# Dense block's normalisation moved into the attention's last batch; the expert ring's first six loads moved under the shared down product

## What was changed

Both dense blocks lose their `layer_norm` block. VectorE normalises batches 0 to 6 in half-round 8 of the attention's last batch, and batch 7 behind its residual; ScalarE takes the roots, TensorE the transposes and ScalarE the copies into `xnT` at the end of the same block. `wg` and `wu` are loaded there too, once the last key and value products are done; `wu` lies where the key and value weights were. Layer 1's small biases are loaded at the dense block's start. The ring lies where the up product's tiles were, and in layer 0 its first six loads are issued when the last up product is done. The diff, cut to its core:

```diff
-        xn = env.acc if with_rows else sb("ln_xn", [S, B, D])
+        xn = sb("ln_xn", [S, B, D])
         pT = [cx.enter_context(nc.psum_tensor(env.name(f"ln_pT{n}"), [P, DC, S], F32)) for n in range(2)]
         stats_done, var_done, std_done, rstd_done = sem("stats_done"), sem("var_done"), sem("std_done"), sem("rstd_done")
-        xn_done, turned, copied, env.rows_out = sem("xn_done"), sem("turned"), sem("copied"), sem("rows_out")
+        xn_done, turned, copied = sem("xn_done"), sem("turned"), sem("copied")
...
-                if with_rows:
-                    for t in range(B):
-                        sp.wait_ge(xn_done, t + 1)
-                        sp.dma_start(env.xn_rows[t * S:(t + 1) * S, :], xn[:, t, :]).then_inc(env.rows_out, 16)
...
-        wk = [sb(f"wk{part}", [P, DC, D], F32R) for part in ("_high", "_low")]
-        wv = [sb(f"wv{part}", [P, DC, D], F32R) for part in ("_high", "_low")]
-        wo = sb("wo", [P, DC, D])
+        wk, wv = env.wide_first[0:2], env.wide_first[2:4]
+        wo, qT, first_values, aoT, *last_probs = env.wide_later
...
-        ctx = [sb(f"ctx{part}", [P, DC, SK], F32R) for part in ("_high", "_low")]
+        ctx = env.mid_first
...
+                sp.wait_ge(piece_mm, B * NPIECE)
+                sp.dma_start(env.wg, env.gate_w).then_inc(env.gate_in, 16)
+                sp.dma_start(env.wu[:, :, :], env.w_up).then_inc(env.up_in, 16)
+                for t in range(B):
+                    sp.wait_ge(xn_done, t + 1)
+                    sp.dma_start(env.xn_rows[t * S:(t + 1) * S, :], xn[:, t, :]).then_inc(env.rows_out, 16)
...
+                pe.wait_ge(exp_done, B * (2 * H))
+                for t in range(B):
+                    pe.wait_ge(xn_done, t + 1)
+                    if t >= HPC:
+                        pe.wait_ge(xn_copied, t - HPC + 1)
+                    for c in range(DC):
+                        last = pe.transpose(ps[t % HPC][:, c * S:(c + 1) * S], xn[:, t, c * P:(c + 1) * P], ident[0:S, 0:S])
+                    last.then_inc(xn_turned, 1)
...
+                def layer_norm_of(t0, t1):
+
+                    part = 1 if t0 else 0
+                    dve.wait_ge(res_done, t1 + 1)
+                    for t in range(t0, t1):
+                        dve.bn_stats(stats[:, t, :], x[:, t, :]).then_inc(stats_done, 1)
+                    for t in range(t0, t1):
+                        dve.wait_ge(stats_done, t + 1)
+                        dve.bn_aggr(mv[:, t, :], stats[:, t, :]).then_inc(var_done, 1)
+                    dve.wait_ge(var_done, t1 + part)
+                    dve.tensor_scalar(stats[:, t0:t1, 0], mv[:, t0:t1, 1], EPS, None, ALU.add).then_inc(var_done, 1)
+                    dve.wait_ge(std_done, part + 1)
+                    dve.reciprocal(rstd[:, t0:t1], std[:, t0:t1]).then_inc(rstd_done, 1)
+                    dve.wait_ge(rstd_done, part + 1)
+                    for t in range(t0, t1):
+                        dve.tensor_scalar(xn[:, t, :], x[:, t, :], mv[:, t, 0:1], rstd[:, t:t + 1],
+                                          ALU.subtract, ALU.mult).then_inc(xn_done, 1)
...
+                        if h == NHALF and not left:
+                            layer_norm_of(0, B - 1)
...
                 over_batches(body)
+                layer_norm_of(B - 1, B)
...
+                def roots(t0, t1, part):
+                    act.wait_ge(var_done, t1 + part + 1)
+                    act.activation(std[:, t0:t1], stats[:, t0:t1, 0], ACT.Sqrt).then_inc(std_done, 1)
+                roots(0, B - 1, 0)
+                for t in range(B):
+                    if t == 3:
+                        roots(B - 1, B, 1)
+                    act.wait_ge(xn_turned, t + 1)
+                    act.activation(xnT[:, :, t * S:(t + 1) * S],
+                                   ps[t % HPC][:, 0:DC * S].rearrange("p (c q) -> p c q", c=DC), ACT.Copy).then_inc(xn_copied, 1)
...
-        wg, hT = sb("wg", [P, DC, EX]), sb("hT", [P, FC, T])
-        wu = sb("wu", [P, DC, UPW])
-
-        wd = [sb("wd", [P, 8, D]), wu[:, 0:2, :].rearrange("p c (m n) -> p (c m) n", n=D)]
+        hT = sb("hT", [P, FC, T])
+
+        wd = [sb("wd", [P, 8, D]), env.wu[:, 0:2, :].rearrange("p c (m n) -> p (c m) n", n=D)]
...
-        layer_norm(nc, env, True, [(wg[:, :, :], gate_w, gate_in), (wu[:, :, :], w_up, up_in)] + (
-            [] if swiglu else [(b1[:, :], b_up, up_in), (gb[:, :], gate_b.broadcast_to([P, E]), small_in),
-                               (rowb[:, :], b_down.broadcast_to([P, D]), small_in)]))
+        gate_in, up_in, small_in = env.gate_in, env.up_in, sem("small_in")
...
-        xs = [sb(f"xs{part}", [P, DC, T], F32R) for part in ("_high", "_low")]
-        ws = [[sb(f"ws{n}{part}", [P, DC, NM, P], F32R) for part in ("_high", "_low")] for n in range(2)]
+        xs, ws = env.xs, [env.ws[0:2], [env.ws[2], sb("ws1_low", [P, DC, NM, P], F32R)]]
...
+                if not swiglu:
+                    sp.dma_start(b1[:, :], b_up).then_inc(up_in, 16)
+                    sp.dma_start(gb[:, :], gate_b.broadcast_to([P, E])).then_inc(small_in, 16)
+                    sp.dma_start(rowb[:, :], b_down.broadcast_to([P, D])).then_inc(small_in, 16)
...
+                if swiglu:
+
+                    sp.wait_ge(up_mm, NP_)
+                    for n in range(RING):
+                        sp.dma_start(env.ring[:, n, :, :], env.w_expert[n]).then_inc(env.ring_in[n], 16)
...
-        ring = sb("ring", [P, RING, DC + FI, D])
+        ring = env.ring
...
-                for n in range(RING):
-                    load(n, n)
...
+            env.mid_first = first("left", *[([P, DC, SK], F32R)] * 2)
+
+            weights = [([P, DC, D], F32R)] * 4
+            attends = first("right", *weights, ([P, DC, D], F32), ([P, DC, T], F32), ([P, KC, D], F32),
+                            ([P, DC, S], F32), *[([S, SK], F32)] * 2)
+            env.wide_first, env.wide_later = attends[0:4], attends[4:]
+            NM = 2 if layer == 0 else 1
+            env.wu, *rest = first("right", ([P, DC, 2048], F32), *[([P, DC, T], F32R)] * 2, *[([P, DC, NM, P], F32R)] * 3,
+                                 ([P, G, EX - 1 if layer == 0 else EX], F32R))
+            env.xs, env.ws, env.chosen_r = rest[0:2], rest[2:5], rest[5]
...
+                    env.ring = right.enter_context(nc.sbuf_tensor(f"ring{layer}", [P, RING, DC + I0 // P, D], F32, side="right"))
+                    env.ring_in = [semaphore(f"ring_in{n}") for n in range(RING)]
+                    attend(layer)
+                    routing_tables(layer, held_here)
+                    dense_and_route(nc, env, layer, *dense_args)
+                experts()
+                combine(nc, env, layer)
```

More of the change, by code:

```diff
@@ L55, with layer_norm @@
     pass
-def layer_norm(nc, env, with_rows, loads, inputs=None):
+def layer_norm(nc, env, loads, inputs=None):
     with ExitStack() as cx:
@@ L158, in attention @@
         x, xnT, ident = env.x, env.xnT, env.ident
-        wk = [sb(f"wk{part}", [P, DC, D], F32R) for part in ("_high", "_low")]
-        wv = [sb(f"wv{part}", [P, DC, D], F32R) for part in ("_high", "_low")]
-        wo = sb("wo", [P, DC, D])
+        wk, wv = env.wide_first[0:2], env.wide_first[2:4]
+        wo, qT, first_values, aoT, *last_probs = env.wide_later
         bq, bk, bv = sb("bq", [P, DC]), sb("bk", [P, DC]), sb("bv", [P, DC])
-        qT = sb("qT", [P, DC, T])
         q_done = sem("q_done")
-        ctx = [sb(f"ctx{part}", [P, DC, SK], F32R) for part in ("_high", "_low")]
+        ctx = env.mid_first
         SPLIT = ((0, 256), (256, 512), (512, SK))
@@ L179, in attention @@
             first_in = env.semaphore("first_in")
-            layer_norm(nc, env, False, (
+            layer_norm(nc, env, (
                 (wq[:, :, :], w_q, wq_in), (bq[:, :], b_q, wq_in), (wk_raw[:, :, :], w_k, kv_in[0]),
@@ L259, in attention @@
         kT = [sb(f"kT{part}", [P, DC, SK], F32R) for part in ("_high", "_low")]
-        v = [sb(f"v{p}", [P, KC, D]) for p in range(2)]
+        v = [first_values, sb("v1", [P, KC, D])]
         qb = [[sb(f"qb{p}{part}", [P, DC, S], F32R) for part in ("_high", "_low")] for p in range(2)]
-        probs = [sb(f"probs{n}", [S, SK]) for n in range(2 * HPC)]
+        probs = [sb(f"probs{n}", [S, SK]) for n in range(2 * HPC - 2)] + last_probs
         pTs = sb("pTs", [P, 2, HPC, KC, S])
-        aoT = sb("aoT", [P, DC, S])
         NG = H // HPC
@@ L288, in attention @@
         passed = sem("passed")
+        xn, stats, mv, std, rstd = env.xn, env.ln_stats, env.ln_mean_var, env.ln_std, env.ln_rstd
+        stats_done, var_done, std_done, rstd_done = sem("stats_done"), sem("var_done"), sem("std_done"), sem("rstd_done")
+        xn_done, xn_turned, xn_copied = sem("xn_done"), sem("xn_turned"), sem("xn_copied")
         NHALF = 2 * NG
@@ L759, in _, with dense_and_route @@
                 over_batches(body)
-def dense_and_route(nc, env, layer, E, K, gate_w, gate_b, w_up, b_up, w_down, b_down):
```

(61 more changed lines are left out.)

## What the kernel has to compute

```python
    x = x + jnp.tanh(g_xattn[0]) * _L0_xattn_ref(_layernorm(x, axis=-1), ctx_1024, ctx_1024, mask_Bx1xSxS2_ik0, ...)
    x = x + jnp.tanh(g_ffn[0]) * _L0_ffn_ref(_layernorm(x, axis=-1), ...)
    x = x + jnp.tanh(g_xattn[1]) * _L1_xattn_ref(_layernorm(x, axis=-1), ctx_1024, ...)
    x = x + jnp.tanh(g_ffn[1]) * _L1_ffn_ref(_layernorm(x, axis=-1), ...)
```

## The kernel as it stood

| | before |
|---|---|
| median of 3 runs | 2332.31 us |
| profiled execution | 2332.47 us, span 2330.7 us |
| PE busy | 2126.0 us (91%) |
| DVE busy | 1274.6 us (55%) |
| ACT busy | 1019.2 us (44%) |
| POOL busy | 545.9 us (23%) |
| DMA | 293.08 MB, mean 126 GB/s |

### Profiler output for the unedited kernel

One profiled execution on the slowest core, in us unless ns is written; L12 is line 12 of the kernel. 1 busy time (PEld: TensorE's weight loads), 2 busy tenths in 40 slices (PEclk: granted clock), 3 DMA queues, 4 the chain that ended last, 5 costly groups with the idle time before them and its releaser, 6 DMA issues. The chain is left out here.

```text
span 2330.7 us, 39613 instructions
## 1 busy us (share of the span) xinstructions
PE 2126.0 (91%) x13354; PEld 1512.5 (65%) x13355; DVE 1274.6 (55%) x2788; ACT 1019.2 (44%) x2362; POOL 545.9 (23%) x544
## 2 busy tenths in 40 slices
PE   6999999987996999999579999999889979999995
PEld 3777777766943444444257777777678437777773
DVE  4677777765731222222256777777540127777775
ACT  2566666653210111111135666666533016665663
POOL 3000000001573455555330000000024002233221
PEclk9999999996998999999889999999779989999997
DMA  7000000003018999999430000000032046666552
GB/s 276 27 32 32 32 32 32 7 1 141 1 29 291 334 317 350 341 308 284 101 127 27 27 27 27 27 27 2 1 142 68 5 163 229 249 228 231 197 184 70
DMA packets 67469, 293.08 MB, mean 126 GB/s; under 512 B 11866, under 2 KB 12268, under 8 KB 48004
## 3 DMA queue, kind: packets, MB, share of 16 engines
q1 hardware_dynamic: 45812, 251.57, 28.9%
q0 software_dynamic: 21520, 39.68, 7.9%
HBM read 259.74 MB, written 37.24 MB: 127 GB/s over the span
## 5 line engine op out<-in xcount | busy, mean ns | idle before, releaser
L695 ACT ACTIVATE probs<-ps,less_max 100x362 f32<-100x362 f32 (+1 forms) x512 | 282.7, 563 | 162.4 <-DVE less_max L570 88.7
L1370 PE MATMUL pgu<-ring,xT 128*128 x560 | 266.3, 598 | 4.7 <-DVE xT L1438 2.0
L681 ACT ACTIVATE pTs<-pt 128x300 f32<-128x300 f32 x512 | 189.5, 426 | 125.0 <-PE pt L472 123.9
L472 PE MATMUL pt<-ident,probs 100*128 100x100 f32 (+1 forms) x1536 | 184.0, 257 | 34.2 <-ACT pTs L681 32.2
L472 PEld LDWEIGHTS pt<-ident,probs 100*128 100x128 f32 (+1 forms) x1536 | 156.4, 141 | 71.8 <-issue 44.9
L604 DVE TENSOR_SCALAR probs<-probs,factor 100x362 f32<-100x362 f32 (+1 forms) x512 | 178.4, 412 | 1.7
L1370 PEld LDWEIGHTS pgu<-ring,xT 128*128 128x128 f32 x560 | 99.8, 191 | 111.0 <-issue 110.8
L1727 DVE TENSOR_TENSOR ws_low<-w,ws_high 128x2048 fp32r<-128x2048 f32 x63 | 142.9, 2290 | 24.2 <-ACT ws_high L1658 24.2
L570 DVE CUSTOM_DVE_ANT_0 ps<-ps,madd 100x362 f32<-100x362 f32 (+1 forms) x256 | 128.7, 564 | 23.5 <-PE ps L458 23.2
L1384 PE MATMUL pd<-ring,hT 128*128 x280 | 132.2, 595 | 1.9 <-issue 1.2
L1446 DVE COPY hT<-ph 128x256 f32<-128x256 f32 x70 | 29.7, 424 | 190.3 <-PE ph L1376 190.3
(11 more groups left out here) (264 smaller groups left out, 4973.9 us busy)
## 6 DMA issues: line engine op xcount, KB each, us to landing
ring<-in_l_ew SPq DMA_DIRECT2D x64, 1536.0 KB, 8.5
w<-in_l_ew SPq DMA_DIRECT2D x64, 1024.0 KB, 8.0
xnT<-in_ctxT SPq DMA_DIRECT2D x14, 1444.0 KB, 6.6
wu<-in_l_up SPq DMA_DIRECT2D x2, 4096.0 KB, 12.7
b<-in_l_eb SPq DMA_DIRECT2D x8, 1024.0 KB, 4.6
moe_sum<-zrow SPq DMA_DIRECT2D x3, 2048.0 KB, 15.3
moe<-moe_sum SPq DMA_DIRECT2D x24, 200.0 KB
wd<-in_l_down SPq DMA_DIRECT2D x2, 2048.0 KB, 11.1
```

Source lines behind the costliest of these rows:

```text
L472: last = pe.transpose(pt[0:n, half, (kc % 3) * S:(kc % 3 + 1) * S], probs[g % 2 * HPC + j][:, kc * P:kc * P + n], ident[0:S, 0:S])
L681: act.activation(pTs[:, g % 2, j, 3 * half:3 * half + 3, :].rearrange("k c q -> k (c q)"), pt[:, half, 0:3 * S], ACT.Copy).then_inc(t_out, 1)
L695: act.activation(probs[g % 2 * HPC + j][:, k0:k1], ps[j][0:S, 0:k1 - k0], ACT.Exp, bias=less_max[:, g, seg, j:j + 1], scale=-1.0 if masked ...
L1370: last = pe.matmul(pgu[p][:, :], xT[p][:, c, :], wgu[c], start=c == 0, stop=c == DC - 1)
```

## Expected

TensorE, busy 91% of the span, was taken to bound the kernel, so only its waits at three stage borders could yield. 7.6 + 7.6 + 4 + 2, about 21 us, took 2332.3 to 2311 us, range 2300 to 2325.

## On the chip

Run time went down by 1.3%.

| | before | after |
|---|---|---|
| median | 2333.97 us (4 runs, 2325.57 to 2338.07) | 2302.34 us (4 runs, 2302.28 to 2304.17) |
| ratio | | 0.9871, 95% interval 0.9842 to 0.9899 |
| profiled execution | span 2330.7 us | span 2300.6 us |
| PE busy | 2126.0 us (91%) | 2115.5 us (92%) |

The change makes the kernel faster by 1.3%. The same two programs timed once more gave 2304.47 us (6 runs, 2298.28 to 2311.67) against 2327.78 us (11 runs), a ratio of 0.9910, 0.9887 to 0.9932.

What follows compares the result with a forecast made beforehand.

Steps and rivals of the forecast that it cites:

- The idle time: Between last output product and first normalising transpose, TensorE's 7.83 us idle per layer mostly goes: 7.6 us saved in each.
- The transposes: Dense blocks' normalising transposes stay at 6.36 us; seven eighths of them, 5.6 us, cover batch 7's short chain.
- The logits: Gate's logits, 12.18 us, may shrink since TensorE no longer rests before them: 1 us allowed per layer.
- The first gather: Start of layer 0's experts: without ring loads beside it, the gather's 6.8 us from issue's end to rows loses 4 us.
- The other side: Ring loads slow layer 0's scatter: about 18 scatters 22 us late, about 2333 us, up to 2340; slower by over 0.5%: 0.05.

Runs made afterwards that it cites:

- both moves undone: Changed kernel, but all eight batches normalised behind the last residual and the ring loaded at the experts' start: 2330.80 us, ratio 1.0005 to the kernel before.

## Afterwards

### Why the prediction was right, and where its sum was short

The time was forecast at 2311 us, range 2300 to 2325, and was 2302.34 us, 2304.47 us when it was timed again. The main cause is the one forecast: TensorE no longer stands still for the dense blocks' normalisations. From the last output product to the gate's logits the two layers took 21.16 and 21.51 us before and 10.03 and 9.94 us after, 22.7 us together. With the normalisation alone put back behind the last residual, and all else as changed, those borders were 20.22 and 20.56 us, and the kernel took 2324.69 us, 0.9989 times the kernel before (0.9975 to 1.0004).

- **The idle time.** The forecast counted 7.6 of the 7.83 us in each layer. All 7.83 us went: the first transpose begins behind the output product without a wait, and batch 7's short chain costs 0.59 us at the end of the transposes. The cover is thinner than the forecast had it: it saw the statistics and rows of seven batches made while the last batch still runs. The statistics were made under its attention, but then VectorE waited 6.12 us for ScalarE's root, and the rows came only under its output product, until 0.4 us before the first transpose. In layer 0 of the repeat the output product took 4.12 us instead of 5.60, the rows outlasted it by 0.9 us, and the wait for batch 7 grew to 1.36 us.
- **The transposes, the term that was mis-sized.** The forecast left them at 6.36 us and used them as cover. They fell to 3.72 us in each layer, 2.6 us twice (4.49 us in layer 0 of the repeat, where batch 7 came late). In the kernel before they followed 7.83 us without a matrix product and ran at a granted clock of 0.50, which is 1.2 GHz; now they follow the output product at once and ran at 1.00, 2.4 GHz. The change also gave them four banks, the pieces of TensorE's output memory that they take in turn, where they had two. Runs with each alone part the two: 6.36 us with two banks at 0.50, 5.40 us with four at 0.54, 4.66 us with two at 1.00, 3.72 us with four at 1.00. So the clock is worth 1.7 us and the banks 0.95 us. The Trainium skill, "TensorE: Matmul & The Clock Gate", part 1, says that the throttled clock is the default and that activity releases it; the trace agrees in that the clock was 0.50 behind the idle time and 1.00 behind the output product. Why it fell again in the logits, after 0.88 us of idle time, no run here shows.
- **The logits.** The forecast allowed 1 us per layer for a better clock there. Their row fell from 12.18 to 11.55 us in layer 0 and from 12.09 to 11.54 us in layer 1: the clock was down again, 0.53 and 0.52, over nearly the whole of them. In layer 0 only 0.4 us of this reached the scatter, whose start follows the router's work on VectorE (63.4 us behind the logits' start before, 63.0 us after).
- **The first gather.** The forecast took 4 of the 6.8 us from the gather's issue to its rows, an estimate with no row behind its size, and counted seven ring loads ahead of it; six were, the seventh was issued only at about 738 us, when the rows had long come. From issue to rows it takes 2.3 us now, 4.5 us less; the border from the slot table to the first rows went from 12.74 to 8.25 us, and to 12.56 us when the ring's loads alone were put back. The Trainium skill, "DMA: Bandwidth & Descriptors", section "Queues, rings and completion order", says that each DMA engine takes turns between the queues that have work; the trace agrees in that the gather, on GpSimd's queue, took 6.6 to 6.8 us beside the ring's loads on SyncE's queue and 2.3 to 2.4 us without them; the taking of turns itself no run shows.
- **The other side.** The forecast named a scatter slowed by the ring's loads, some 22 us late, as the strongest way to no gain. The loads did run under the scatter (the DMA engines moved 342 and 372 GB/s from 633 to 653 us, 27 GB/s in the like stretches before), but from the scatter's first issue to the table's turning it took 79.85 us against 79.65 us. The latency that the rival feared did come, 6.5 us in the median from a scatter's issue to its landing while the ring was loaded and 2.1 us behind it. Its error was to put these latencies in a row: GpSimd issues the next scatter without waiting for the last to land, and its 56 issues took 74.2 us from the first to the last, against 74.1 us before. The last 18 scatters came when the loads were done.
- **The sum.** The borders gave 27.2 us; the forecast was 21 us, of which 2 were an allowance for the logits that lies outside the borders. The 8 us between are 5.3 us in the transposes, 0.5 us in the idle times, 0.5 us at the gather, and output products that ran 0.5 and 1.0 us shorter in these two traces, which is luck: over the eight traces layer 0's took 4.1 to 6.5 us and layer 1's 5.5 to 6.6 us, with no regard to early or late normalisation. The difference of the medians, 31.6 us at first and 23.3 us in the repeat, lies on either side of 27.

What stays open: with the ring's loads alone put back the kernel took 2314.61 us, 8 us more than the gather's 4.3 us explain. That run's layer 0 experts were 8 us longer in its profile, but with both moves undone, the ring also late, they were not, nor in the kernel before. The changed kernel was not timed beside that run. Against both moves undone, timed beside it, it was 16.2 us faster (2330.80 to 2314.61 us), clear of the noise; the early ring alone was 6.1 us faster (2330.80 to 2324.69 us), within the noise. Whether the early ring saves time behind the gather is not shown.

The rest of the change, the new places in memory, the early loads and one block fewer, brings nothing by itself: with both moves undone the kernel took 2330.80 us, 1.0005 times the kernel before. But with the transfers in the order that they have here, the early load of the up weight is a condition: with it alone delayed to the last residual the kernel took 2319.90 us, and TensorE stood 7.62 us at the block's end while the row stores were issued behind the 4 MB. A late load issued behind the stores was not run.

### What to carry to other kernels

Where a stage's serial head (statistics, a root, a scaling) stands between two stretches of matrix products, compute all but its last part under the stretch ahead, and count in the gain not only the idle time but also the granted clock of the products that follow it. Before pricing a contention by a latency, see whether the issuer waits for each transfer: a stream that is issued at a fixed step hides a longer landing (6.5 us instead of 2.1 us here, for 0.2 us in all), a single gather that an engine waits for does not. When a load is moved with the work, look at what is queued behind it: stores issued right behind 4 MB held a block's end by 7.6 us here.

### What the runs showed that was not expected

In the changed kernel the granted clock rose within the last output product of layer 0's attention (0.50 from 536.8 to 539.0 us, 1.00 from 541.0 us on), stayed at 1.00 over the transposes, and fell back within the logits, which follow after only 0.88 us of idle time: 0.78 from 546.8 to 548.0 us and 0.50 from there to 558.0 us, although TensorE was busy over the whole of them.

SyncE's issues themselves can be held. With the load of the up weight delayed, eight row stores issued from 0.05 us behind the 4 MB load took 9.42 us, one of them 3.86 us, in layer 1 one 6.28 us. In the kernel before, the same stores came 5.9 us behind the issue of the same load, which was still on its way, and took 0.27 to 0.31 us each. So a large load in flight on the queue is not enough; what it is about the closeness that holds the issue is not shown.
